# Routed rows written to DRAM in experts' order, and one contiguous load per expert tile

### What is the reference?

```python
x = x + self_attention(layernorm(x), Wq, bq, Wk, bk, Wv, bv, Wo, bo)       # 16 heads of 16
x = x + cross_attention(ctx, ctx, layernorm(x), mask, W_fc)
x = x + ffn(layernorm(x), router_w, router_b, lang_w, lang_b, w1, b1, w2, b2)

def ffn(x, ...):                                  # 8 experts, w1 256 x 1024, w2 1024 x 256
    lang_probs = softmax(x @ lang_w.T + lang_b)
    router_probs = softmax(x @ router_w.T + router_b + 0.1 * expert_weights(lang_probs))
    top_p, top_i = top_k(router_probs, 2)
    top_p = top_p / top_p.sum(-1)
    h = gelu(x @ w1[e] + b1[e]); y = h @ w2[e] + b2[e]      # for the two chosen experts e
    return sum over the two of top_p * y
```

### What does the change do?

- The normed rows stay in SBUF in rows of 272 words: 256 values, the token number, and eight words that hold the token's gate at each chosen expert's place. `rows` in DRAM, its stores and the lists are gone.
- The indirect DMAs of `listed` scatter these whole rows (1,088 bytes) to `ordered` in DRAM, with one region for each expert.
- A tile is one contiguous load on SyncE's queue (`rows`). GpSimd copies token numbers and gates aside (`meta`).
- The filling of the lists with an empty entry at the start of the program is gone. Instead, 128 empty rows are scattered behind each expert's last row (`padded`, eight indirect DMAs), and tiles from 9 on wait for them.
- All of `w1_rest` is issued before w2; two blocks of w2 wait for the first batch's scatters.
- The sum of cross attention and residual goes to `rows_sb`, from which `out` is stored.

```diff
-W1_AT = (189, 186, 199, 235, 239, 241, 246, 257)
-W2_AT = (248, 240, 250, 258, 267, 270, 278, 278)
+W1_AT = (189, 186, 199, 235, 235, 235, 236, 236)
+W2_AT = (254, 255, 246, 252, 260, 268, 276, 276)
...
-        for name, ahead in (("list", 4), ("gather", 4), ("w1t", 2), ("xturn", 2), ("up_a", 1), ("up_b", 1),
+        for name, ahead in (("rows", 4), ("meta", 3), ("w1t", 2), ("xturn", 2), ("up_a", 1), ("up_b", 1),
                             ("down_a", 0), ("down_b", 0), ("moved_y", 0), ("add", 0)):
...
+            if name == "rows" and j in (EARLY - 3, EARLY - 2):
                 slots[STEADY_AT + j - STEADY].pieces.append((name, TILE, j + 3))
+    slots[POS[CROSS, B - 1] * H + LAG + 46].pieces.append(("padded", CROSS, B - 1))
...
             elif name == "w2":
+                if n < 2:
+                    sp.wait_ge(m.s_listed[0], 16 * TOPK * T * BATCH_ENDS[0])
...
-            elif name == "list":
+            elif name == "rows":
...
                 if n == EARLY:
                     for b in range(1, len(BATCH_ENDS)):
                         sp.wait_ge(m.s_listed[b], 16 * TOPK * T * (BATCH_ENDS[b] - BATCH_ENDS[b - 1]))
+                    sp.wait_ge(m.s_empty, 16 * E)
                     sp.wait_ge(m.s_routed, 2)
...
+                sp.dma_start(m.x_rows[n % X_RING], ordered[bass.ds(row, P), :]).then_inc(m.s_tile_rows[n % X_RING], 16)
...
-            act.dma_start(out_t[:, n * T:(n + 1) * T, :], src).then_inc(m.stored(m.s_out, n)[0], 16)
-            act.dma_start(rows_t[:, n * T:(n + 1) * T, :], dst[:, :, :]).then_inc(m.stored(m.s_rows, n)[0], 16)
...
+            elif name == "store":
+                act.wait_ge(*m.emptied(("proj", CROSS, n)))
+                act.dma_start(out_t[:, n * T:(n + 1) * T, :], m.rows_sb[:, :, :]).then_inc(m.stored(m.s_out, n)[0], 16)
...
+                elif n > 0:
+                    v.wait_ge(m.s_normed[2], n)
+                    v.wait_ge(*m.stored(m.s_out, n - 1))
+                v.tensor_tensor((m.rows_of(n), m.rows_sb[:, :, :])[a], m.bank_of(piece).rearrange("p (t d) -> p t d", t=T), m.rows_of(n),
                                 ALU.add).then_inc(m.frees(piece), 1)
...
             pool.indirect_dma_start(
-                out=table, out_offset=bass.IndirectOffsetOnAxis(ap=m.place[:, k, t:t + 1].bitcast(U32), axis=0),
-                in_=m.entry[:, k, t, :], in_offset=None).then_inc(m.s_listed[b], 16)
+                out=ordered, out_offset=bass.IndirectOffsetOnAxis(ap=m.place[:, k, t:t + 1].bitcast(U32), axis=0),
+                in_=m.xs[:, m.tile_at(t), :], in_offset=None).then_inc(m.s_listed[b], 16)
+
+    def padded():
+
+        pool.wait_ge(*m.filled(("ot", CROSS, B - 1, T - 1)))
+        then(pool.memset, m.empty, 0.0)
+        then(pool.iota, m.empty[:, D:D + 1].bitcast(I32), [[1, 1]], base=NT * P, channel_multiplier=1)
+        pool.wait_ge(chain.sem, chain.n)
+        pool.wait_ge(m.s_routed, 2)
+        for e in range(E):
+            pool.indirect_dma_start(
+                out=ordered, out_offset=bass.IndirectOffsetOnAxis(ap=m.pad[:, e:e + 1].bitcast(U32), axis=0),
+                in_=m.empty, in_offset=None).then_inc(m.s_empty, 16)
...
-            elif name == "gather":
...
+            elif name == "meta":
+                pool.wait_ge(m.s_tile_rows[n % X_RING], 16 * (n // X_RING + 1))
+                pool.tensor_copy(m.list[:, n, 0:1].bitcast(I32), m.x_rows[n % X_RING][:, D:D + 1].bitcast(I32)).then_inc(m.s_meta, 1)
+                pool.tensor_copy(m.list[:, n, 1:META], m.x_rows[n % X_RING][:, D + 1:D + META]).then_inc(m.s_meta, 1)
             elif name == "add":
```

More of the change, by code:

```diff
@@ L35 @@
 BANK = 512
-X_RING, LIST_RING = 3, 4
+X_RING = 3
 HALF = H // 2
@@ L45 @@
 PART = NT * P
-LIST_ROWS = -(-((E - 1) * PART + N_TILES * P) // P) * P
+REGION = PART + P
+ROW = D + 16
+META = 1 + E
 BATCH_ENDS = (4, 6, 8)
@@ L167, in batch_of @@
     return b, slice((BATCH_ENDS[b - 1] if b else 0) * T, (n + 1) * T)
[L171 to L180, removed]
+TILES_AT = ((258, "rows", 0), (259, "rows", 1), (260, "rows", 2), (261, "w1t", 0), (272, "xturn", 0),
+        (275, "xturn", 1), (276, "gelu_table", 0), (276, "meta", 0), (277, "up_a", 0), (277, "rows", 3),
+        (277, "meta", 1), (278, "w1t", 1), (279, "rows", 4), (280, "up_b", 0), (282, "up_a", 1), (283, "w1t", 2),
+        (285, "xturn", 2), (286, "up_b", 1), (286, "meta", 2), (287, "down_a", 0), (288, "down_b", 0),
+        (292, "w1t", 3), (292, "rows", 5), (293, "xturn", 3), (293, "meta", 3), (294, "moved_y", 0), (295, "add", 0),
+        (296, "up_a", 2), (297, "up_b", 2), (297, "rows", 6), (298, "down_a", 1), (299, "up_a", 3), (299, "meta", 4),
+        (300, "down_b", 1), (300, "moved_y", 1), (302, "xturn", 4), (302, "down_a", 2), (302, "w1t", 4),
+        (302, "add", 1), (302, "down_b", 2), (302, "up_b", 3), (302, "meta", 5), (303, "moved_y", 2),
+        (303, "add", 2), (303, "rows", 7), (305, "rows", 8))
 STEADY, STEADY_AT = 3, 304
@@ L268, in schedule @@
     for j in range(STEADY, N_TILES):
-        for name, ahead in (("list", 4), ("gather", 4), ("w1t", 2), ("xturn", 2), ("up_a", 1), ("up_b", 1),
+        for name, ahead in (("rows", 4), ("meta", 3), ("w1t", 2), ("xturn", 2), ("up_a", 1), ("up_b", 1),
                             ("down_a", 0), ("down_b", 0), ("moved_y", 0), ("add", 0)):
-            if j + ahead < N_TILES and (name not in ("list", "gather") or j + ahead > EARLY + 1):
+            if j + ahead < N_TILES and (name != "rows" or j + ahead > EARLY + 1):
                 slots[STEADY_AT + j - STEADY].pieces.append((name, TILE, j + ahead))
-            if name == "list" and j == EARLY - 4:
-                slots[STEADY_AT + j - STEADY].pieces += [(name, TILE, EARLY), (name, TILE, EARLY + 1)]
-            if name == "gather" and j in (EARLY - 3, EARLY - 2):
+            if name == "rows" and j in (EARLY - 3, EARLY - 2):
                 slots[STEADY_AT + j - STEADY].pieces.append((name, TILE, j + 3))
+    slots[POS[CROSS, B - 1] * H + LAG + 46].pieces.append(("padded", CROSS, B - 1))
     return [slots[at] for at in range(first, last)]
@@ L326, in shared @@
         self.w1_sb0 = sb("w1_sb0", [P, E, F])
-        half, w2 = NT * D // 2, E * FC * D
-        self.weights = sb("weights", [P, E * F + half + w2 + P_RING * BANK // 2])
+        half, w2 = NT * ROW // 2, E * FC * D
+        self.weights = sb("weights", [P, NT * ROW + E * F + (STACKS * 2 * HALF * S) + P_RING * BANK])
         self.w1_sb = [self.w1_sb0, self.weights[:, 0:E * F].rearrange("p (e f) -> p e f", e=E)]
-        self.xs = self.weights[:, E * F:E * F + 2 * half].rearrange("p (n d) -> p n d", d=D)
+        self.xs = self.weights[:, E * F:E * F + 2 * half].rearrange("p (n d) -> p n d", d=ROW)
         self.w2_sb = self.weights[:, E * F + half:E * F + half + w2].rearrange("p (e c d) -> p e c d", e=E, c=FC)
@@ L360, in for_attention @@
         self.ctx_keep = under([P, T, D])
-        under = Arena(self.weights[:, E * F + NT * D:])
+        under = Arena(self.weights[:, E * F + NT * ROW:])
         self.stack = [None] * STACKS
@@ L366, in for_attention @@
         self.p = under([P, P_RING, BANK])
-        self.over = sba("over", [P, 3232])
+        self.over = sba("over", [P, 3296])
         first = Arena(self.over)
@@ L391, in for_attention @@
         self.oT = sba("oT", [P, 4, S])
+        self.empty = self.oT[:, :, :].rearrange("p g s -> p (g s)")[:, 0:ROW]
         self.ctx, self.ctxT = sba("ctx", [P, T, D]), sba("ctxT", [P, KC, T, P])
@@ L413, in for_experts @@
         rows = Arena(self.over)
-        self.x_rows, self.xT = [rows([P, D]) for _ in range(X_RING)], [rows([P, KC, P]) for _ in range(2)]
+        self.x_rows, self.xT = [rows([P, ROW]) for _ in range(X_RING)], [rows([P, KC, P]) for _ in range(2)]
         self.y, self.y_gated = rows([P, D]), [rows([P, D]) for _ in range(2)]
-        self.list = rows([P, N_TILES, 2])
+        self.list = rows([P, N_TILES, META])
         self.tile_expert, self.tile_row = rows([P, N_TILES], I32), rows([P, N_TILES], I32)
@@ L421, in for_experts @@
         self.tiles, self.ends, self.gap, self.full = (rows([P, E]) for _ in range(4))
-        self.early = rows([P, E + 1])
+        self.early, self.last, self.pad = rows([P, E + 1]), rows([P, 1]), rows([P, E], I32)
         self.sums = rows([P, E, E])
@@ L428, in for_experts @@
         self.hidT = [last([P, FC, P]) for _ in range(2)]
-        self.hidT.append(self.xs[:, 0:2 * T, :].rearrange("p t (c q) -> p (t c) q", q=P))
+        self.hidT.append(self.weights[:, E * F:E * F + FC * P].rearrange("p (c q) -> p c q", q=P))
     def signals(self):
@@ L454, in signals @@
         self.s_ctx_load = [sem(f"ctx_load{i}") for i in range(2)]
-        self.s_out, self.s_rows = ([sem(f"stored_{x}{i}") for i in range(2)] for x in ("out", "rows"))
+        self.s_out = [sem(f"stored_out{i}") for i in range(2)]
         self.s_dve, self.s_pool = sem("dve_chain"), sem("pool_chain")
```

(72 more changed lines are left out.)

69 lines of the change are left out of this document (28 added, 41 removed).

### Where does the old version spend its time?

One profiled execution on the slowest core, in us unless ns is written; L12 is line 12 of the kernel. 1 busy time (PEld: TensorE's weight loads), 2 busy tenths in 40 slices (PEclk: granted clock), 3 DMA queues, 4 the chain that ended last, 5 costly groups with the idle time before them and its releaser, 6 DMA issues.

```text
span 710.1 us, 16211 instructions
## 1 busy us (share of the span) xinstructions
PE 666.0 (94%) x5099; PEld 519.4 (73%) x5099; DVE 479.4 (68%) x1307; ACT 431.2 (61%) x849; POOL 290.0 (41%) x547
## 2 busy tenths in 40 slices
PE   8878999999999999999986789999999999999996
PEld 4555576666666666666554478899999999999995
DVE  2496687785876877868871334537878787878781
ACT  3444657576575778777553576756565656656551
POOL 4233334354333465534273263544434242434322
PEclk9999999999999999999999799999999999999999
DMA  5546345454555555774699472133222222222121
GB/s 135 149 130 162 116 129 161 145 162 134 142 157 161 162 151 159 219 196 139 184 223 146 142 208 54 24 25 55 34 44 37 41 38 38 41 36 45 32 30 24
DMA packets 55845, 78.29 MB, mean 110 GB/s; under 512 B 15374, under 2 KB 45297, under 8 KB 54737
## 3 DMA queue, kind: packets, MB, share of 16 engines
q1 hardware_dynamic: 42441, 62.37, 33.2%
q0 software_dynamic: 8512, 10.26, 9.6%
q10 hardware_dynamic: 4808, 4.61, 2.2%
HBM read 54.52 MB, written 22.35 MB: 108 GB/s over the span
## 4 chain that ended last, share of the span: by engine, by line
PE 72%; DMA 5%; DVE 5%; issue 4%; ACT 4%; SPq 4%; POOL 4%; ACTq 1%; POOLq 0%; DVEq 0%
PE attention_psum L756 19%; PE attention_psum L763 19%; PE attention_psum L748 6%; PE attention_psum L698 5%; PE attention_psum L717 5%; DMA rows<-rows_sb 4%; PE attention_psum L796 4%; PE attention_psum L642 3%; PE attention_psum L653 3%; PE attention_psum L647 3%; DVE neg_max L1239 2%; SPq L573 2%; PE attention_psum L806 1%; PE attention_psum L834 1%; ACT weights L944 1%
## 5 line engine op out<-in xcount | busy, mean ns | idle before, releaser
L1239 DVE TENSOR_REDUCE neg_max<-attention_psum 128x2 f32<-128x512 f32 x256 | 165.5, 683 | 38.0 <-PE attention_psum L698 37.6
L927 ACT ACTIVATE weights<-attention_psum 128x512 f32<-128x512 f32 x256 | 147.2, 595 | 69.4 <-PE attention_psum L717 52.6
L1023 ACT ACTIVATE weights<-attention_psum,b_sb 128x128 f32<-128x128 f32 x312 | 89.0, 369 | 104.5 <-PE attention_psum L756 101.3
L756 PEld LDWEIGHTS attention_psum<-over,v 128*128 128x128 f32 x1248 | 146.5, 193 | 2.4 <-issue 0.4
L756 PE MATMUL attention_psum<-over,v 128*128 128x128 f32 x1248 | 147.6, 277 | 0.0
L763 PE MATMUL attention_psum<-weights 128*128 x624 | 141.9, 381 | 0.1
L1516 POOL DMA_INDIRECT out<-over x39 | 64.5, 1654 | 156.7 <-DVE over L1307 144.7
L763 PEld LDWEIGHTS attention_psum<-weights 128*128 128x128 f32 x624 | 116.1, 191 | 14.7 <-issue 0.4
L1291 DVE STREAM_TRANSPOSE over<-over 32x64 f32<-32x64 f32 x496 | 116.8, 236 | 6.4
L717 PE MATMUL attention_psum<-weights 102*128 102x256 bf16 (+1 forms) x512 | 102.6, 274 | 12.8 <-ACT weights L927 11.1
L698 PE MATMUL attention_psum<-weights 99*128 99x256 bf16 x512 | 98.7, 275 | 5.9 <-DVE neg_max L1239 5.5
(11 more groups left out here) (169 smaller groups left out, 755.0 us busy)
## 6 DMA issues: line engine op xcount, KB each, us to landing
parts<-weights SPq DMA_DIRECT2D x96, 128.0 KB
weights<-parts SPq DMA_DIRECT2D x64, 192.0 KB
weights<-parts SPq DMA_DIRECT2D x64, 128.0 KB
weights<-in_L_ffn_w SPq DMA_DIRECT2D x8, 1024.0 KB
weights<-parts SPq DMA_DIRECT2D x64, 64.0 KB
w_sb<-in_L_ffn_w SPq DMA_DIRECT2D x8, 512.0 KB
weights<-in_L_ffn_w SPq DMA_DIRECT2D x8, 512.0 KB
weights<-in_x SPq DMA_DIRECT2D x8, 256.0 KB, 3.2
```

The source lines that it names most:

```text
L756: last = pe.matmul(m.hT_bank[j % 2][:, c * P:(c + 1) * P], m.w1t[j % 2][:, k, c * P:(c + 1) * P], m.xT[j % 2][:, k, :], start=(k == 0), st ...
L927: act.activation(m.p[:, u % P_RING, :], m.b_bank[u % B_RING], ACT.Exp, scale=SCALE[ORDER[u // H][0]]).then_inc(m.b_free[u % B_RING], 1)
L1023: last = act.activation(m.hidT[n % HIDDEN][:, c, :], m.hT_bank[n % 2][:, c * P:(c + 1) * P], ACT.Gelu, bias=m.b1_sb[:, bass.ds(gelu_expert ...
L1239: v.tensor_reduce(m.neg_max[:, :, h:h + 1], m.a_bank[u % A_RING].rearrange("p (t k) -> p t k", t=T), AXX, ALU.max, negate=True).then_inc(m ...
```

### What were the times without the change?

| what | value |
|---|---|
| time of the profiled execution; its span | 712.2 us; 710.1 us |
| busy PE / DVE / ACT / POOL | 94% / 68% / 61% / 41% of the span |
| 380 to 400 us: PE busy, granted clock, DMA share, GB/s | 9.75 of 20 us, 0.74, 0.65, 133 |
| 460 to 700 us: PE busy, granted clock, DMA share, GB/s | 240.00 of 240 us, 1.00, 0.26, 37 |
| L1291, VectorE transposes of tiles 8 to 38 | 496, mean 236 ns |
| L1506, gathers on GpSimd | 39, mean 993 ns |

### What was expected?

The prediction took the kernel, where the change acts, as TensorE-bound except for one hole near 384 us. It summed -12 + 10.5 us, with 0 to 4 us possibly lost besides, to no change that matters: 714 us, range 704 to 723.

### Faster or slower?

Faster: a run takes 0.9% less time than it did.

The kernel after takes 708.84 us, median of 4 runs (708.13 to 709.78), against 716.11 us before in the same job (4 runs, 714.28 to 718.11). The ratio is 0.991, 95% interval 0.9881 to 0.994: faster by about 1%. The profiled executions lie closer together, with spans of 707.3 us after and 710.1 us before; a second trace of the kernel before, among the experiments, has a span of 714.1 us.

What follows compares the result with a forecast made beforehand.

Steps and rivals of the forecast that it cites:

- The hole: Near 384 us ScalarE waits 9.8 us for w1, TensorE 11.1 us for ScalarE; removal should save about 10 + 2 us.
- The wait at tile 9: Tile 9's loads wait for eight scatters of empty rows behind tile 5's add: about 8.5 us of new TensorE idle.
- 2 us at half clock: After the new idle before tile 9, TensorE loses again some 2 us at half clock.
- faster end: Fills land early enough before tile 9 and only the hole's 12 us count: 703 us; chance of faster 0.38.
- The reserve of 0 to 4 us: Possible loss because the first tiles' rows load behind two blocks of w2 that wait for the wide scatters.
- -12 + 10.5 us: Sum over the kernel: hole and half clock removed, against new idle and half clock at tile 9; 714 us forecast.

### Why was the prediction right in its range and wrong in its middle?

The main cause, outright: the change won some 13 to 18 us and gave about 11 us back. It won them because the routing no longer writes thousands of 8-byte entries to DRAM while the experts' weights are loading. Leaving out the first batch's 2,048 narrow writes in the kernel before, with its order of loads kept, took it from 714.12 to 700.03 us. Some of these 14.1 us may come from what left with the writes: their issue on GpSimd, and the lists' wait for them. It gave 11 us back because the eight scatters of empty rows hold up tile 9 and GpSimd. Writing them from SyncE instead took the new kernel to 698.8 us, where the new kernel with only the order of w1's loads put back took 709.58 us in the same job and the kernel before 712.16 us. The gain is thus 13.4 or 14.1 us by these runs, and 18 us if the 10.8 us are added to the 7.3 us between the medians of before and after.

- **The hole, size right for the trace it was read from, cause wrong.** The prediction said that ScalarE waits for w1 because w1 is queued behind w2, and that the new order of loads removes this hole. The hole went, but not for that. The new order alone, put into the kernel before, took 712.68 us against 714.12 us, interval 0.9957 to 1.0022. w1 came in time and the hole moved on to the first gathered tile. And in the new kernel, w1 put back among the blocks of w2 left no hole: 709.58 us, with ScalarE waiting 0.29 us. The step that failed is to read a wait on a queue as a matter of its order, without asking why the queue moved 162 GB/s with all its engines busy. The stretch of the trace from 360 to 376 us held the answer. That the forecast kept its gain is luck: the same change made the scattered rows wide. The Trainium skill, "DMA: Bandwidth & Descriptors", section Specifications, says that a transfer under 512 bytes does not run at line rate and that the engine does a read-modify-write for it. The traces agree that such writes are slow: with the new order alone the narrow scatters took a median of 8.5 us to land, and the last before the hole 13.14 us, where the scatters of 1,088-byte rows in the new kernel took a median of 2.5 us. That the engine reads first, no run here shows.
- **A second wait behind the first.** The chain that ended last in the trace of the kernel before (start, us, what) passes through the hole by the store of the normed rows, not by w1:

```profile
365.85 28.75 DMA rows<-rows_sb
```

  ScalarE needs this store's end, at 394.60 us, before it norms the next sequence's rows. So with w1 in time it would by this row have stood there almost as long, had the store landed no sooner. The narrow writes held up w1, this store and the lists at once, and a new place for w1 could help only the first. With the narrow writes left out, the store landed 9.6 us after its issue.
- **How the narrow writes reach the weights.** The weights' queue moved 9.6 KB per microsecond of an engine with them, 23.9 KB without them and 23.0 KB beside the wide rows. The Trainium skill, "DMA: Bandwidth & Descriptors", section Queues, rings and completion order, says that each engine takes its queues in turn. That would let slow entries of one queue hold the packets of the others; the traces show the slowing and not the turns. Entries of 8 bytes also lie beside each other in the lists, and no run separates their width from that.
- **The gain, sized from one trace.** The prediction took 12 us from a trace with a wait of 9.84 us. Against that trace the new kernel starts the first tile's down 428.19 - 416.28 = 11.91 us earlier. A second trace of the same kernel has a wait of 16.23 us, its execution took 716.15 us where the first took 712.2 us, and against it the lead is 433.73 - 416.28 = 17.45 us. The medians of the kernel before were 716.11, 714.12 and 712.16 us in three jobs, so which of the two is the usual one stays open.
- **A term that was missing.** From the first tile's down to tile 8's up the kernel before took 54.49 us and the new one 51.53 us, so the lead grew by 2.96 us. Before, ScalarE issued two stores between norming the rows and its next work, and TensorE then waited 1.12 us for ScalarE; the granted clock over 440 to 460 us was 0.93. After, one store goes earlier, this wait is gone, and the clock is 1.00. In the second trace of the kernel before and with the new order alone the wait is there, the clock is 1.00 over 440 to 460 us, and the stretch takes 52.8 us. So 1.3 us came with both stores in every trace, and the rest only where the clock fell. That the store's place causes this was not isolated by a run.
- **The wait at tile 9, right.** The prediction put tile 9's rows behind eight fills of 1.29 us and worked out 8.5 us of idle and 2 us at half clock. Measured: 8.77 us and 2.35 us. Two small errors cancelled: from the end of tile 5's add, tile 9's up came after 20.5 us where 18.9 us were forecast, and TensorE wanted it after 11.8 us and not 10.7 us. What the prediction did not see is a second wait nearly as long: with the fills moved ahead of the adds of tiles 3 to 5 the kernel took 704.59 us, because the adds came later and TensorE stood 4.03 us for them. So its faster end, fills that only land early enough, needed GpSimd free of them too.
- **The reserve of 0 to 4 us, hardly spent.** The prediction allowed this much because the first tiles' rows load behind two blocks of w2. By the traces it was about 1 us at most: from ScalarE's first copy of w1 to the first down the new kernel took 35.3 us, and the kernel before with the narrow writes left out, whose loads have no such wait, 34.3 us.
- **The sum.** The prediction had -12 + 10.5 us on 715.33 us, so 714 us and no change that matters; none of the reserve stands in it. The result is 708.84 us, inside the range of 704 to 723 us, and faster by 1%, which had 0.38 of the chances. On the two first traces the terms were -11.91, -2.96 and +11.27 us, so 3.60 us ahead after tile 9's up where the forecast had 1.5 us. Against the second trace of the kernel before they were -17.45, -1.28 and +11.27 us, so 7.46 us, near the 7.27 us between the medians. So the forecast missed by the hole of the slower executions and by the missing term, and hardly by the new wait.

### What carries over to other kernels?

When a load comes late, look at the rate of its queue before its place in it. Here the engines were busy at a low rate because of another queue, whose own row showed 1.0% of their time. Look also for what ends right behind the wait that you remove: here a store and the lists were late for the same reason. Writing whole rows in order can be cheaper than writing lists of 8 bytes, even at a hundred times the bytes. And what a change adds on an engine that is mostly idle, here eight scatters on GpSimd, counts by what stands behind it in that engine's order: the empty rows lay in one piece, and a plain DMA of another queue, which could write them, saved 10.8 us.

### What did the runs show of the hardware that was not expected?

- Scattered writes of 8 bytes, eleven scatters of 128 issued over 360 to 376 us and 1.0% of the engines' time in their own queue's row, went with 9.6 KB per microsecond of an engine on the weights' queue, against 23.9 KB without them. Ten scatters of 1,088-byte rows issued in the same stretch left it at 23.0 KB.
- An indirect DMA of 128 rows takes GpSimd about 1 us (0.95 to 1.09 us for most, 1.23 us for the first of a row of them) and 0.30 us to the next, for 8 bytes a row and for 1,088 alike.
- The hole's length changed between executions of one kernel, 9.84 and 16.23 us of wait. Without the first batch's narrow writes four runs lie within 697.15 to 700.41 us, and with them thirteen within 711.51 to 718.52 us in the same job.
